# The copy of a convolution's input shifted by three columns: made by GpSimd instead of loaded again

**Profile.** How to read it: one execution, slowest core, us unless ns; L and a number is a source line. 1 busy time by engine, 2 the same in 40 slices (tenths; PEclk the granted TensorE clock), 3 DMA queues, 4 the chain that set the end, 5 groups by cost and what they waited for, 6 DMA issues and landing times.

```text
span 1895.5 us, 35080 instructions; the slowest of 8 cores (1866.3 to 1895.5 us)
## 1 busy us (share of the span) xinstructions
PE 1478.6 (78%) x14219; PEld 817.4 (43%) x14219; DVE 1694.1 (89%) x1471; ACT 1349.5 (71%) x1914; POOL 1284.4 (68%) x548
## 2 busy tenths in 40 slices
PE   1279789797797977979779797799658888756665
PEld 0244345354454544535435454354435555442221
DVE  5849999999999999999999999999939998966664
ACT  0047888787787887978878787788658987735552
POOL 2029997797977979879788797889417876802111
PEclk9579999898998989989899898999779999858787
DMA  9911011010110101101011010100099999769997
GB/s 300 316 49 53 26 53 57 24 57 16 54 55 24 56 23 57 46 23 57 24 56 46 23 57 23 56 13 23 28 245 233 271 254 246 200 119 218 237 224 154
DMA packets 159685, 194.03 MB, mean 102 GB/s; under 512 B 9628, under 2 KB 117260, under 8 KB 156196
## 3 DMA queue, kind: packets, MB, share of 16 engines
q1 hardware_dynamic: 156644, 186.98, 37.4%
q0 software_dynamic: 2880, 4.80, 0.9%
HBM read 140.62 MB, written 51.12 MB: 101 GB/s over the span
## 4 chain that ended last, share of the span: by engine, by line
DVE 75%; DMA 8%; SPq 7%; PE 4%; issue 2%; POOL 2%; ACT 1%; POOLq 0%; ACTq 0%; DVEq 0%
DVE ps L1388 48%; DVE arena L1388 6%; DVE arena L1399 5%; DMA arena<-in_x 5%; SPq L545 4%; DVE arena L1372 3%; DVE arena L1508 2%; DVE arena L1504 2%; DVE arena L1492 2%; SPq L440 2%; DMA arena<-v_scratch 2%; DVE arena L1499 2%; POOL arena L655 2%; DMA arena<-x_scratch 1%; DVE arena L1324 1%
## 5 line engine op out<-in xcount | busy, mean ns | idle before, releaser
L655 POOL TENSOR_TENSOR arena<-arena 128x1024 f32<-128x1024 f32 (+1 forms) x384 | 986.6, 2573 | 169.0 <-ACT arena L769 126.7
L1048 PE MATMUL ps<-arena 128*128 128x512 f32 x1728 | 830.7, 623 | 10.9 <-ACT arena L741 7.1
L1388 DVE SCALAR_TENSOR_TENSOR ps<-arena,dw,ps 128x1024 f32<-128x1024 f32 (+1 forms) x576 | 706.5, 1268 | 3.6
L769 ACT ACTIVATE arena<-arena,dw 128x1024 f32<-128x1024 f32 (+1 forms) x432 | 477.6, 1146 | 39.7 <-POOL arena L655 39.7
L1048 PEld LDWEIGHTS ps<-arena 128*128 128x128 f32 x1728 | 322.2, 198 | 342.7 <-issue 319.4
L1388 DVE SCALAR_TENSOR_TENSOR ps<-arena,dw 128x1024 f32<-128x1024 f32 (+1 forms) x96 | 256.9, 2676 | 11.3 <-ACT arena L754 11.3
L1060 PE MATMUL ps<-ident,arena 128*128 128x128 f32 x762 | 127.8, 291 | 156.0 <-DVE arena L1388 106.7
L741 ACT ACTIVATE arena<-ps,bias_u 128x512 f32<-128x512 f32 x288 | 197.4, 686 | 50.8 <-PE ps L1048 50.4
L1060 PEld LDWEIGHTS ps<-ident,arena 128*128 128x128 f32 x762 | 98.7, 150 | 264.7 <-DVE arena L1388 110.9
L793 ACT ACTIVATE arena<-ps 128x512 f32<-128x512 f32 (+1 forms) x191 | 113.2, 595 | 102.1 <-PE ps L1060 102.1
L1301 PE MATMUL ps<-arena 128*26 128x128 f32 (+1 forms) x1536 | 125.7, 487 | 58.5 <-ACT arena L964 57.2
(11 more groups left out here) (168 smaller groups left out, 1724.3 us busy)
## 6 DMA issues: line engine op xcount, KB each, us to landing
arena<-x_scratch SPq DMA_DIRECT2D x170, 192.0 KB, 6.7
arena<-in_x SPq DMA_DIRECT2D x24, 1024.0 KB, 11.4
arena<-in_x SPq DMA_DIRECT2D x16, 1536.0 KB, 9.2
arena<-in_x SPq DMA_DIRECT2D x32, 768.0 KB, 8.1
arena<-v_scratch SPq DMA_DIRECT2D x32, 768.0 KB, 8.5
v_scratch<-arena SPq DMA_DIRECT2D x45, 512.0 KB, 2.6
x_scratch<-arena SPq DMA_DIRECT2D x32, 256.0 KB, 4.7
out<-arena SPq DMA_DIRECT2D x68, 78.0 KB
```

Of the source, the lines that this page charges most:

```text
L655: nc.gpsimd.tensor_tensor(acc, acc if z > 1 else part(e - 1), part(e), ALU.add).then_inc(pool_step, 1)
L769: A(prod[:, slot, r0 * W:r1 * W].rearrange("p (r w) -> p r w", w=W), ubuf[:, m, r0 + dy:r1 + dy, dx:dx + W], ACT.Copy, scale=dw[:, m, 3 * ...
L1048: ins = mm(ps[:, 4 + t % 2, :], wc[:, k, P * m:P * (m + 1)], xin[:, odd, k, TILE * j:TILE * (j + 1)], start=(k == 0), stop=(k == G - 1))
L1388: V.scalar_tensor_tensor(out=dst if last else acc, in0=ubuf[:, m, r0 + dy:r1 + dy, dx:dx + W], scalar=dw[:, m, 3 * dy + dx:3 * dy + dx + 1 ...
```

**Old kernel.**

- time, median of 3 runs (lowest to highest): 1893.48 us (1892.0 to 1897.88)
- span of the profiled execution, slowest of 8 cores: 1895.5 us (cores 1866.3 to 1895.5)
- the 7x7 convolution's matmuls, on the slowest core: from 1700.6 to 1883.5 us
- matmuls in that stage (L1301): 104.8 + 24.1 us busy
- ScalarE's copies (L964), 32x6336, x15: 82.4 us, 5495 ns each; idle before, for DMA: 76.0 us
- ScalarE's padding (L955): 3 pieces, 1.06 us per unit
- VectorE's copies (L1619), x30: 78.8 us; idle before, for DMA: 59.1 us
- VectorE's results out of PSUM (L1639, L1642): 33.3 + 8.7 us
- GpSimd's store issues (L440), x60: 39.7 us
- load of one window (L545): 192 KB, 6.6 us from issue to landing
- DMA in 1760 to 1780 us: share 1.13, 239 GB/s

**Task.**

```python
x = x + _L0_conv_ref(_gn(x), ...)     # layer norm, 1x1 and 3x3 convolutions, attention over channels
x = x + _L1_conv_ref(_gn(x), ...)

def _L1_conv_ref(x, w_avg, b_avg, w_max, b_max, w_mix, gamma, beta):
    b, c, h, w = x.shape
    x_w = gelu(x.mean((2, 3)) @ w_avg.T + b_avg + x.max((2, 3)) @ w_max.T + b_max)
    xr = (x_w[:, :, None] * w_mix[None, :, :]).reshape(b, c, 7, 7)
    Gx = sqrt(sum(xr * xr, axis=(2, 3), keepdims=True))
    Nx = Gx / (Gx.mean(axis=1, keepdims=True) + 1e-6)
    kern = gamma[None] * (xr * Nx) + beta[None]
    # every channel of every image has its own 7x7 kernel, padding 3
    return conv(x.reshape(1, b * c, h, w), kern.reshape(b * c, 1, 7, 7), groups=b * c)
```

**Change tried.** The far copy is no longer loaded from unit 1 on. GpSimd makes it from the base copy, once this has landed and its padding is set, on the queue on which it also issues stores; the base copy becomes one column wider, and the matmuls wait for GpSimd's copy. Unit 0 is loaded as before.

```diff
-XS = XW + FAR - 1
+XS = XW + FAR
...
-        far_in = [sem(f"far_in{i}") for i in range(XW_SLOTS)]
+        far_in = sem("far_in")
+        pool_shifted = sem("pool_shifted")
...
         def copies_of(u):
-            return range(SHIFTS) if u < UNITS_AHEAD else (0, FAR)
+            return range(SHIFTS) if u < UNITS_AHEAD else (0,)
...
-            for g in range(NU // STORE_UNITS):
-                pool.wait_ge(job_copied, JOBS * STORE_UNITS * (g + 1))
-                store_windows(nc.gpsimd.dma_start, g, range(pool_stores(g)), og_pool_stored)
+            def shift_far(u):
+
+                pool.wait_ge(base_in[u % XW_SLOTS], 16 * loads_of(u, 1))
+                pool.wait_ge(pads_filled, u + 1)
+                nc.gpsimd.tensor_copy(xw[u % XW_SLOTS][WIN_Y * FAR:WIN_Y * (FAR + 1), :, :, 0:XW],
+                                      xw[u % XW_SLOTS][0:WIN_Y, :, :, FAR:FAR + XW]).then_inc(pool_shifted, 1)
+
+            for u in range(UNITS_AHEAD, XW_SLOTS):
+                shift_far(u)
+            for u in range(NU):
+                g, nth = divmod(u, STORE_UNITS)
+                if nth == STORE_UNITS - 1:
+                    pool.wait_ge(job_copied, JOBS * (u + 1))
+                    store_windows(nc.gpsimd.dma_start, g, range(pool_stores(g)), og_pool_stored)
+                if u + XW_SLOTS < NU:
+                    shift_far(u + XW_SLOTS)
...
                 pe.wait_ge(base_in[u % XW_SLOTS], 16 * loads_of(u, 1))
-                pe.wait_ge(far_in[u % XW_SLOTS], 16 * loads_of(u, FAR))
                 pe.wait_ge(pads_filled, u + 1)
                 if u >= UNITS_AHEAD:
                     pe.wait_ge(act_shifted, u + 1 - UNITS_AHEAD)
                     pe.wait_ge(dve_shifted, u + 1 - UNITS_AHEAD)
+                    pe.wait_ge(pool_shifted, u + 1 - UNITS_AHEAD)
+                else:
+                    pe.wait_ge(far_in, 16 * loads_of(u, FAR))
```

More of the change, by code:

```diff
@@ L546, in load_windows @@
                                  x1_dram[OUT_Y * v:OUT_Y * v + WIN_Y, UC * u:UC * (u + 1)]
-                                 ).then_inc((far_in if r else base_in)[u % XW_SLOTS], 16)
+                                 ).then_inc(far_in if r else base_in[u % XW_SLOTS], 16)
             for T in range(T2 + 3):
```

**Outcome.** Slower: a run takes 1.5% more time than it did.

The changed kernel takes 1922.16 us (median of 4 runs, 1921.97 to 1922.27) against 1892.74 us for the kernel before (median of 4 runs): 1.0147 times the time before, interval 1.0121 to 1.0173. It is slower by 29.4 us. Its profiled execution has a span of 1920.2 us, 24.7 us more than before; the slowest core is core 7 in both.

The account below looks back on a forecast made before the run. The prediction took DMA as the limit before, then GpSimd's and VectorE's copies in series, likeliest 13 us per unit. Adding 1 us for 14 units, +13 us, to 1893.5 us gave about 1906 us, range 1872 to 1975.

Parts of the forecast that it names:

- The loads set the pace before: Last stage: DMA paced each unit at 12.05 us; without five 192 KB loads, bytes alone would need 7.8 us.
- GpSimd's copy costs 6.7 us: Last stage, GpSimd's new 32x7920 copy: 6.7 us at a memset's 0.84 ns per element, nearly a lower bound.
- The two copies exclude each other: Last stage: GpSimd's copy doesn't run beside VectorE's, so times add: 4.28 + 0.98 + 6.7 = 12.0 us per unit.
- A unit grows by 1 us, 13 us in all: Last stage: copies plus up to 2.4 us of store issues, likeliest 13 us per unit; +1 us for 14 units.
- An earlier unit 2 offsets a later last unit, 6 us each, so the two add nothing: Ends of the last stage: last unit's far copy ends 6 us later, unit 2 arrives about 6 us sooner.
- The change acts on the last stage alone: Whole kernel: only the last stage, sixteen units of twelve channels, is affected; nothing was added for earlier work.

**Why the prediction was right in direction and short by more than half.**

The forecast was 1906 us, 13 us slower, in a range of 1872 to 1975 us. Measured: 1922.16 us, 29.4 us slower. The main cause is that GpSimd's copy and VectorE's fast copies can't run at the same time, so that every unit of the stage pays for most of GpSimd's 6.8 us on VectorE's queue: with GpSimd's copy cut to one column and nothing else changed, so that the far copy is neither loaded nor made, the kernel took 1841.58 us, 3% less than before, with a unit at 8.09 us; with the full copy the unit is 13.5 us in the steady stretch, against 12.05 us before.

- **The loads set the pace before.** Right. Bytes alone gave 7.8 us a unit as the limit without the far loads; 8.09 us was measured without the copy, where VectorE's 7.9 us and transfers at a share of 1.02 to 1.07 both lie close. VectorE's wait for landings fell from 59.1 to 0.3 us in the changed kernel.
- **GpSimd's copy costs 6.7 us**, an estimate from a memset's 0.84 ns per element. Right: 6.81 to 6.84 us wherever it ran undisturbed, 0.86 ns per element.
- **The two copies exclude each other.** Right, and now shown: when VectorE made its shifted copies by a reduction instead, all of GpSimd's copies took 6.81 to 6.84 us though VectorE worked longer. The Trainium skill, SBUF — State Buffer, section "SBUF: two separate sides", says that a GpSimd operation and a VectorE operation in a two-port fast mode share one pair of memory ports, and that whichever starts first holds it for the whole instruction; the trace agrees (a cast of 0.36 us took 6.86 us beside GpSimd's copy). VectorE: DVE Perf Modes of the Trainium skill, section "The perf-mode tier table", gives a reduction the 1x mode only, and an f32 copy within SBUF 2x; the trace agrees with 8.39 us for 7920 elements by reduction, against 4.28 us for the copy.
- **A unit grows by 1 us, 13 us in all.** The total came out, partly by luck. From unit 2's copies to the last unit's, 13 steps took 168.9 us instead of 155.8, 13.1 us more. But the steady unit grew by about 1.5 us; the last ten steps cost 14.2 us more than before, and the first three 1.1 us less. The sum added the three copies, 12.0 us, and up to 2.4 us for GpSimd's store issues. What it lacked is that VectorE works in order: while a copy of 0.98 us stands still, the 2.62 us of results out of PSUM stand behind it. So the bounds are VectorE's 7.9 us plus all of GpSimd's copy, or that less what falls on the 2.62 us: 14.7 to 12.1 us. In the steady stretch 1.8 to 2.4 us in two units fall on them, about 1 us a unit, which is most of the way from 14.7 to the measured 13.5 us. The traces suggest that the store issues added nothing and even helped, as they held the copy back: with all stores on SP, GpSimd idle for 70.4 us of the 155 us from 1750 to 1905, the unit was 14.3 us and the kernel took 1931.45 us.
- **An earlier unit 2 offsets a later last unit, 6 us each, so the two add nothing.** This step failed; together they cost 6.3 us. Unit 2's copies did begin sooner, 8.1 us after unit 1's instead of 12.9 us, which is worth 4.8 us. But the last unit's matmuls began 17.0 us after VectorE started on its copies instead of 5.9 us, 11.1 us later. The forecast let VectorE's pair stand still for one copy of GpSimd; GpSimd was still on the unit before, so the pair stood still for most of that copy and then for the last unit's, and took 16.63 instead of 5.27 us.
- **The change acts on the last stage alone.** This failed too: what comes ahead of the stage stood in the sum at nothing, without a reason, and cost 5.4 us. GpSimd's first copy, for unit 1, runs while VectorE still builds the kernel values. The cast waited 6.5 us for it, and the stage began 5.4 us later in the profile. With that copy put behind the kernel values the cast took 0.36 us and the kernel 1919.9 us. In its profile the last unit's matmuls began 4.4 us sooner after the first product with the kernel values (209.3 instead of 213.7 us); the times alone, with overlapping intervals, don't show the gain.

The profile's account: 5.4 us at the begin, 13.1 us along the steps, -4.8 us at unit 2, 11.1 us at the last unit and -0.1 us behind it make the 24.7 us between the two profiled spans. The remaining 4.7 us of the medians' difference lie between executions: the profiled one of the kernel before was the longest of its four, 1897.88 us against their median of 1892.74 us, while the changed kernel's, 1921.97 us, lay near its median.

**What to carry to other kernels.**

Before work is moved to GpSimd, look at what VectorE does at that moment: here its fast on-chip copies (0.54 ns per element) and a cast did not overlap with a GpSimd copy, and VectorE's whole queue stood still, while a reduction at 1.06 ns per element and results out of PSUM did overlap. Add GpSimd's time to VectorE's queue, not to an idle engine's, and take off only what falls on passes that do overlap. Where the work of two units can pile up behind one pass, as GpSimd's copies did at the last unit, count both. Look for the first use of the moved work too, since it may run into an earlier stage whose small operations are on the critical path.

**What the runs showed that was not expected.**

- Two engines that both look full (GpSimd 20.00 of 20 us, VectorE 19.86) can each be standing still much of the time: one pair of VectorE's copies took 16.0 us where it takes 5.3 us undisturbed.
- Freeing GpSimd's queue of its store issues made the unit longer in the profile, 14.3 instead of 13.5 us. The trace shows its copies asking for their turn at another moment; that this alone is the cause is not shown.
- The turn goes back and forth between the engines: a waiting GpSimd copy gets in between two VectorE copies that stand back to back, so that VectorE's small copy takes 7.5 us instead of 0.98 us.
